# A one-hot block in 32 comparisons, and another buffer for the first batch of gathered rows

**Profiler page.** The page is one execution under the profiler, slowest core; times in us unless marked ns, Lnnn a source line. Parts: engine busy times, 40 slices in busy tenths (PEclk is TensorE's granted clock), DMA queues, the critical chain, the costliest instruction groups (busy, mean ns, idle before and its releaser), DMA issues.

```text
span 1625.5 us, 13086 instructions
## 1 busy us (share of the span) xinstructions
PE 650.8 (40%) x4346; PEld 494.4 (30%) x4346; DVE 1074.2 (66%) x1908; ACT 350.8 (22%) x576; POOL 911.6 (56%) x763
## 2 busy tenths in 40 slices
PE   2433410167951489599994223111111111111111
PEld 2333410045741476466653222111111101111110
DVE  8999997967599988864924665273333633273355
ACT  1111131122422133222222222131112111131131
POOL 2665656265342200007725788777777777777771
PEclk9666655556665565755555555555555555555555
DMA  3111200000000030001000000010001100010000
GB/s 106 39 39 52 66 0 0 0 0 1 1 0 0 0 17 1 0 28 22 8 4 5 8 8 7 8 20 7 8 8 9 20 8 8 8 20 8 8 8 15
DMA packets 47777, 23.48 MB, mean 14 GB/s; under 512 B 28821, under 2 KB 46487, under 8 KB 47332
## 3 DMA queue, kind: packets, MB, share of 16 engines
q0 software_dynamic: 18848, 6.69, 4.6%
q1 hardware_dynamic: 28868, 16.02, 3.9%
HBM read 17.54 MB, written 5.11 MB: 14 GB/s over the span
## 4 chain that ended last, share of the span: by engine, by line
POOL 45%; PE 20%; issue 17%; DVE 16%; ACT 2%; POOLq 0%; DMA 0%; DVEq 0%; ACTq 0%
POOL hidden L625 24%; POOL xn L625 11%; DVE sort L1158 7%; DVE sort L1157 6%; PE pt L957 6%; PE pt L946 5%; POOL arena L528 3%; POOL arena L527 2%; POOL arena L530 2%; POOL arena L563 1%; PE pt L978 1%; POOL xn L553 1%; PE pt L911 1%; PE pt L986 1%; POOL h L532 1%
## 5 line engine op out<-in xcount | busy, mean ns | idle before, releaser
L625 POOL DMA_INDIRECT hidden<-table,src_main x352 | 389.5, 1107 | 146.6 <-issue 107.0
L1157 DVE TENSOR_TENSOR sort<-sort 128x512 f32<-128x512 f32 (+1 forms) x306 | 284.7, 930 | 3.6 <-ACT sort L634 1.2
L1158 DVE TENSOR_TENSOR sort<-sort 128x512 f32<-128x512 f32 (+1 forms) x306 | 271.2, 886 | 0.0
L625 POOL DMA_INDIRECT xn<-table,src_main x160 | 180.5, 1128 | 48.8 <-issue 48.8
L1479 DVE TENSOR_TENSOR_SCAN top<-fence,pt 128x128 f32<-128x128 f32 (+1 forms) x20 | 8.4, 419 | 238.7 <-ACT is_end L634 238.7
L1050 PE MATMUL pt<-ident,packed 128*128 128x128 f32 (+1 forms) x20 | 8.6, 429 | 323.2 <-ACT packed L634 323.2
L634 ACT ACTIVATE arena<-pt 128x512 f32<-128x512 f32 (+3 forms) x128 | 74.0, 591 | 196.4 <-PE pt L957 86.9
L946 PE MATMUL pt<-turned_x,w_s 64*128 64x512 f32 x128 | 108.1, 990 | 1.2 <-ACT hidden L722 1.2
L957 PE MATMUL pt<-w_s,hidden 128*128 128x64 f32 x512 | 107.6, 397 | 0.0
L957 PEld LDWEIGHTS pt<-w_s,hidden 128*128 128x128 f32 x512 | 101.9, 304 | 12.7 <-issue 12.7
L869 PE MATMUL pt<-tok_w,arena 128*128 128x128 f32 x256 | 59.0, 424 | 111.4 <-ACT arena L634 111.4
(11 more groups left out here) (326 smaller groups left out, 1565.2 us busy)
## 6 DMA issues: line engine op xcount, KB each, us to landing
arena<-in_x SPq DMA_DIRECT2D x16, 512.0 KB, 3.6
hidden<-table,src_main POOLq DMA_INDIRECT x352, 2.4
xn<-table,src_main POOLq DMA_INDIRECT x160, 2.4
sort<-in_L_ffn_edge_index SPq DMA_DIRECT2D x2, 1024.0 KB, 5.9
out<-h SPq DMA_DIRECT2D x3, 512.0 KB, 3.3
flat<-zeros SPq DMA_DIRECT2D x1, 1280.0 KB
flat<-sort SPq DMA_DIRECT2D x1, 1024.0 KB, 3.8
x_rows<-table,x_src POOLq DMA_INDIRECT x64, 2.4
```

The source lines that it names most:

```text
L625: g.indirect_dma_start(rows[b % RING][:, c, :], None, table, bass.IndirectOffsetOnAxis(ap=src_main[:, at:at + 1], axis=0))\
L1157: v.tensor_tensor(lesser, lo, hi, ALU.min).then_inc(S["sorted_ops"], 1)
L1158: v.tensor_tensor(greater, lo, hi, ALU.max).then_inc(S["sorted_ops"], 1)
```

**Timings so far.**

- time, median of 3 runs: 1631.06 us
- profiled execution, its own time: 1627.24 us
- its span: 1625.5 us
- DVE busy: 1074.2 us (66%)
- POOL busy: 911.6 us (56%)
- PE busy: 650.8 us (40%)
- ACT busy: 350.8 us (22%)
- chain that ended last: POOL 45%, PE 20%, issue 17%, DVE 16%, ACT 2%
- DMA, mean over the span: 14 GB/s

**Task.**

```python
h = (x_flat @ W_gat).reshape(M, HEADS, NUM_EXPERTS)       # 4 heads, 4 experts
a_src, a_dst = (h * att_src).sum(-1), (h * att_dst).sum(-1)
e = leaky_relu(a_src[src] + a_dst[dst], 0.2)
e_max = segment_max(e, dst, M)
ee = exp(e - e_max[dst])
alpha = ee / (segment_sum(ee, dst, M)[dst] + 1e-16)
agg = segment_sum(h[src] * alpha[:, :, None], dst, M) + b_gat
scores = layernorm(agg).reshape(M, HEADS, NUM_EXPERTS).mean(1)
topk_s, topk_i = top_k(scores, 2)
w = softmax(topk_s)
for ei in range(4):                                        # gated experts
    g = where(topk_i == ei, w, 0).sum(-1)
    out += g[..., None] * (gelu(x @ W1[ei] + b1[ei]) @ W2[ei] + b2[ei])
```

**Modification.** The one comparison of 128 x 4096 elements with two broadcast inputs becomes one comparison per column, 128 x 128 elements against a scalar per partition (32 instructions in a MAIN batch, 16 in an EXTRA batch). The three row buffers are taken in another order, so that the first batch gathers into `xn`, and the wait for the experts stands before the second batch.

```diff
-        rows = [carve(hidden[0], 0, MC, ROW)[0], carve(hidden[1], 0, MC, ROW)[0],
-                carve(xn_flat, TILES * F - MC * ROW, MC, ROW)[0]]
+        rows = [carve(xn_flat, TILES * F - MC * ROW, MC, ROW)[0],
+                carve(hidden[0], 0, MC, ROW)[0], carve(hidden[1], 0, MC, ROW)[0]]
...
             pool.wait_ge(S["src_ready"], 1)
-            pool.wait_ge(S["expert_ready"], NE * NG)
             for b in range(N_MAIN):
+                if b == 1:
+                    pool.wait_ge(S["expert_ready"], NE * NG)
                 if b >= RING:
                     pool.wait_ge(S["row_free"], b - RING + 1)
...
-                v.tensor_tensor(hot[b % 2][:, 0:ph.cols], iota[:].unsqueeze(1).broadcast_to([P, ph.cols, P]),
-                                node.unsqueeze(2).broadcast_to([P, ph.cols, P]), ALU.is_equal)\
-                 .then_inc(ph.sem("hot_ready"), 1)
+                for c in range(ph.cols):
+                    ins = v.tensor_scalar(hot[b % 2][:, c], iota[:], node[:, c:c + 1], None, ALU.is_equal)
+                ins.then_inc(ph.sem("hot_ready"), 1)
```

**Predicted.** The prediction took GpSimd's indirect DMAs to set the pace from 866 us to the last gather. It summed 39 + 40 - 6 = 73 us saved, giving 1558 us, with a range of 1541 to 1594 us.

**Effect.** New time over old: 0.9547, so faster.

The changed kernel takes 1556.03 us (median of 4 runs, 1552.05 to 1562.89) against 1630.53 us (1629.29 to 1631.91): a ratio of 0.9547 with a 95% interval from 0.9512 to 0.9583, 74.5 us less. The profiled execution took 1555.09 us, with a span of 1553.3 us.

The account below looks back on a forecast made before the run.

Parts of the forecast that it names:

- GpSimd bounds the stretch and VectorE has slack: From 866 us to the last gather GpSimd sets the pace, waiting for nothing but 0.3 us of issue.
- a gather beside the old comparison took 4.30 us instead of 0.94: In each one-hot block, the gather beside VectorE's 4.42 us comparison takes 3.36 us too many.
- small comparisons to let the gathers through between them: In the one-hot blocks, comparisons of 3 to 6 us per block let descriptors through, leaving about 0.5 us of stall each.
- The lock of a two-port tensor_scalar: Rival, one chance in five: the 32 comparisons shut GpSimd out as long as one did; only 39 us gained, 1592 us.
- an earlier fourth batch: Gathers of the fourth batch start at about 969 us instead of 1007.7, gaining 39 us.
- twelve one-hot blocks behind it without their stall: Behind the fourth batch's start, twelve blocks each lose a 3.36 us stall, 40 us more gained.
- stalls that would remain: In the one-hot blocks behind the fourth batch's start, about 0.5 us of stall left per block, 6 us taken off.
- The new wait: Before the fourth batch GpSimd idles some 20 us, until VectorE frees the first batch's buffer at about 970 us.

**Why the prediction was right.**

**The main cause.** The kernel fell from 1630.5 to 1556.0 us for two reasons. The one-hot comparison stopped holding off GpSimd's indirect gathers, which set the pace from the first gather at 866 us to the last at 1591 us; and the first batch of gathers no longer waits for the experts. The first is the larger part: with the comparisons in scalar form alone and the old buffer order, the kernel took 1568.5 us, 64 less than the 1632.6 us of the kernel before beside it; with the new buffer order alone it took 1604.5 us, 28 less.

**GpSimd bounds the stretch and VectorE has slack.** This was the first step of the prediction, and it held: VectorE's own time for a one-hot block (32 columns) went up, from 4.42 us for one instruction to 5.3 to 5.7 us for 32 (512 pieces have 89.2 us of busy time against 70.7 us), and the kernel still got faster by 74.5 us. With a fourth row buffer on top it took 1534.8 us, and the gathers still waited for nothing but 0.3 us of issue each.

**What held the gathers off.** The prediction read off the trace that a gather beside the old comparison took 4.30 us instead of 0.94, and expected small comparisons to let the gathers through between them. The stall and its end came as forecast, but the reason given for the end is not the one that the runs show: it is not the gaps. With 32 small comparisons that read both inputs from SBUF, a gather was held beside 17 of 18 stretches of them, as a rule for 5.15 us, and the kernel took 1621.9 us; with one comparison of 4.42 us that read one input from PSUM, none was held, and it took 1560.8 us. What counts here is whether VectorE reads two tensors from SBUF; that the change removed the second tensor along with the length was luck, as far as the prediction's reason goes. The Trainium skill has the rule ("SBUF — State Buffer", "Who interferes with whom"): a VectorE instruction with two SBUF inputs contends with a GpSimd instruction that reads SBUF. These traces agree, with 4.30 and 5.15 us for a gather, and show that an indirect gather counts as such an instruction. The lock of a two-port tensor_scalar, which the prediction named from the same section and gave one chance in five of keeping the time at 1592 us, was not seen: gathers beside the scalar comparisons of the changed kernel took 0.94 to 0.96 us.

**The sizes.** The prediction summed 39 us for an earlier fourth batch, 40 us for twelve one-hot blocks behind it without their stall, and took off 6 us for stalls that would remain: 73 us, 1558 us. Stretch by stretch the profiles give 29.5 us for the fourth batch, which started at 978.2 instead of 1007.7 us, and 42.7 us behind it. The first is less mainly because the source rows were known 7.4 us later in the profiled execution, in work that the change does not touch (764.6 instead of 757.2 us); measured from there it is 36.9 us. The second is more because the 6 us of remaining stalls did not appear and three of the old stalls were over 5 us. That the sum came out within 2 us is partly luck: the two misses nearly cancel.

**The new wait.** The prediction had GpSimd idle some 20 us before the fourth batch, since VectorE frees the first buffer only once the extra edges are done. It idled 21.6 us there. This is also the main reason why the two parts of the change do not add up: alone they give 64 and 28 us, together 74.5, because the early start and the stall-free first batches both run into the same wait. With a fourth buffer the wait was gone, and the kernel took 92.6 us less than the kernel before beside it, as much as the two parts together.

**What to carry to other kernels.**

Where GpSimd's indirect DMAs set the pace, look in the timeline for long ones and see what VectorE runs beside them: an operation with two SBUF tensors can hold a gather up for its whole length (4.30 us instead of 0.94 here), and a scalar per partition, or one input from PSUM, can be worth more than a faster VectorE instruction (64 us here, with comparisons that took VectorE longer). Cutting such an operation into pieces that still read two tensors from SBUF did not help here (1621.9 us). Before starting a producer earlier, find the next wait on its buffers; an early start is worth only what lies between the old wait and that one.

**What the runs showed of the hardware beyond that.**

A held gather ended 0.82 us after VectorE's work with two SBUF tensors, both behind one instruction of 4.43 us and behind 32 pieces of 6.55 us in all, so such pieces can act as one hold. They do not always: in 17 of 18 stretches of pieces one gather got through (0.98 us in the block shown) and the next was held to the end, but beside 64 pieces in a row five gathers passed in 0.94 or 0.95 us, the last of them 5.19 us after the first piece. Why those pass stays open.

The changed kernel still has such stalls beside other operations of VectorE: where it multiplies f32 tensors of 128x1024 from SBUF, a gather took 1.96 us. All 512 gathers together take 508.6 us, some 25 us more than at 0.945 us each.

The comparison of 128x4096 took 4.42 us whether its lane numbers came from SBUF as bf16 or from PSUM as f32, so nothing was lost by reading from PSUM.

The time at which the source rows were known varied between profiles, 757.1 us with the comparisons alone, 759.4 with the order alone, 764.6 in the changed kernel, and 771.9 in each of the two kernels with tensor_tensor in pieces or from PSUM. None of these edits acts there. The delay arises in the sort, where VectorE waited 61.0 us for ScalarE in the kernel before, 73.7 in the changed one and 75.2 and 75.3 in the last two. Such shifts can blur a comparison of medians, which is why the readings above rest on stretches; what moves them was not tried.
